# Edge messages of a graph network: the gathered row is added by VectorE, and three tiles become four deep

### What does this kernel compute?

```python
    def _L2_gnn_ref(x, edge_index, edge_attr, W, b, gamma, beta):
        ...
        row, col = (edge_index[0], edge_index[1])
        msg_in = jnp.concatenate([x[row], x[col], edge_attr], axis=-1)
        h = msg_in @ W + b
        mu = jnp.mean(h, axis=-1, keepdims=True)
        var = jnp.mean(jnp.square(h - mu), axis=-1, keepdims=True)
        h = (h - mu) * jax.lax.rsqrt(var + LN_EPS) * gamma + beta
        msg = jax.nn.relu(h)
        out = jax.ops.segment_sum(msg, row, num_segments=x.shape[0])
        return out
```

### What was edited?

The product of the identity with the gathered rows is taken out. VectorE adds the hidden product in PSUM to the gathered rows, in place in the ring, and squares, scaling, shift and relu then work on the ring's slot; so a slot is held until the message is made (`p.msg`) and no longer only until the products (`p.hmm`). Turned one-hots, turned attributes and messages have four buffers in place of two; the lags between the stages grow. The staging copy of the payload in this pass goes. The row of target numbers (`lo_rows`), broadcast to all partitions in three passes, becomes bfloat16.

```diff
-        lo_rows = dram("lo_rows", (TILES * P,))
+        lo_rows = dram("lo_rows", (TILES * P,), BF16)
...
-        lo_bc = take((4, G * P))
-        onehot_t = take((2, G * P))
+        lo_bc = take((4, G * P), BF16)
+        onehot_t = take((4, G * P))
...
-        attr_t = take((2, G * P))
-        hid = take((2, G, D))
-        msg = take((2, G, D))
+        attr_t = take((4, G * P))
+        msg = take((4, G, D))
...
-            gathers(p3, q_tab, D, pay_a_i, p3.hmm, 0, rows)
+            gathers(p3, q_tab, D, pay_a_i, p3.msg, 0, rows)
...
# ScalarE
-                    wait(act, p.hmm, s - 1)
-                    act.activation(attr_t[:, k % 2], ps[:, k % 2, :], ACT.Copy).then_inc(p.trc, 1)
-                g = s - 2
+                    wait(act, p.hmm, s - 3)
+                    act.activation(attr_t[:, k % 4], ps[:, k % 2, :], ACT.Copy).then_inc(p.trc, 1)
+                g, kk = s - 4, (k - 4) % RING
...
-                        act.activation(square[:, j, :], hidden_bank(kk)[:, j * P:(j + 1) * P], ACT.Square, accum_out=spread[:, kk, 0, j:j + 1]).then_inc(p.var, 1)
+                        act.activation(square[:, j, :], rows[:, (kk * G + j) * D:(kk * G + j + 1) * D], ACT.Square, accum_out=spread[:, kk % 4, 0, j:j + 1]).then_inc(p.var, 1)
...
-                g, kk = s - 4, (k - 4) % 4
+                g, kk = s - 6, (k - 6) % RING
...
-                        ins = act.activation(msg[:, kk % 2, j], hid[:, kk % 2, j], ACT.Relu, scale=spread[:, kk, 2, j:j + 1])
+                        ins = act.activation(msg[:, kk % 4, j], rows[:, (kk * G + j) * D:(kk * G + j + 1) * D], ACT.Relu, scale=spread[:, kk % 4, 2, j:j + 1])
...
# TensorE
-                g, (kk, gu) = s - 1, back(k, u, 1, RING)
+                g, kk = s - 2, (k - 2) % 4
...
-                    pe.wait_ge(p.got[kk], gu * (16 * G) + (p.got0 + 16 * G))
...
-                    wait(pe, p.std, g - 3)
-                    wait(pe, p.hid, g - 3)
+                    wait(pe, p.added, g - 3)
...
-                        pe.matmul(o, lhsT=attr_t[:, kk % 2, j * P:(j + 1) * P], rhs=wc[:, 2, :], start=True, stop=False)
-                        pe.matmul(o, lhsT=ident[:, :], rhs=rows[:, at:at + D], start=False, stop=False)
-                        m = pe.matmul(o, lhsT=onehot_t[:, kk % 2, j * P:(j + 1) * P], rhs=p_all[:, bass.ds(bl[j] * D, D)], start=False, stop=True)
+                        pe.matmul(o, lhsT=attr_t[:, kk, j * P:(j + 1) * P], rhs=wc[:, 2, :], start=True, stop=False)
+                        m = pe.matmul(o, lhsT=onehot_t[:, kk, j * P:(j + 1) * P], rhs=p_all[:, bass.ds(bl[j] * D, D)], start=False, stop=True)
                     m.then_inc(p.hmm, 1)
-                g, kk = s - 5, (k - 5) % RING
+                g, kk = s - 8, (k - 8) % 4
...
# VectorE
-                g, kk = s - (AHEAD + 3), (k - (AHEAD + 3)) % RING
-                done, kd = s - (AHEAD + 6), (k - (AHEAD + 6)) % 2
+                a, (ka, ua) = s - (AHEAD + 4), back(k, u, AHEAD + 4, RING)
+                g, kk = s - (AHEAD + 5), (k - (AHEAD + 5)) % RING
+                done, kd = s - (AHEAD + 9), (k - (AHEAD + 9)) % 2
...
-                if live(s, GROUPS):
-                    stage_edges(p, s, k)
...
+                if live(a, GROUPS):
+                    gathered = rows[:, ka * G * D:(ka + 1) * G * D]
+                    dve.wait_ge(p.got[ka], ua * (16 * G) + (p.got0 + 16 * G))
+                    dve.wait_ge(p.hmm, a + 1)
+                    dve.tensor_tensor(gathered, hidden_bank(ka), gathered, ALU.add).then_inc(p.added, 1)
...
-                    dve.tensor_tensor(hid[:, kk % 2], hidden_bank(kk).rearrange("p (j f) -> p j f", f=D),
-                                      gamma2[:, :].unsqueeze(1).to_broadcast([P, G, D]), ALU.mult).then_inc(p.hch, 1)
+                    dve.tensor_tensor(hidden, hidden, gamma2[:, :].unsqueeze(1).to_broadcast([P, G, D]), ALU.mult).then_inc(p.hid, 1)
```

More of the change, by code:

```diff
@@ L76, in __init__ @@
         self.zero = own["zero"]
-        self.pst = own["pst"]
+        self.pst = own.get("pst")
         self.oh = own["oh"]
@@ L95, in __init__ @@
         self.std = own["std"]
-        self.hch = own["hch"]
+        self.added = own["added"]
         self.hid = own["hid"]
@@ L244, in gnn_program @@
         rows_b = dram("rows_b", (P * 2 * TILES, ROW_B), BF16)
-        lo_rows = dram("lo_rows", (TILES * P,))
+        lo_rows = dram("lo_rows", (TILES * P,), BF16)
         pool_words = 2 * 12936
         big = sb("big", [P, pool_words])
-        work = sb("work", [P, 14720])
+        work = sb("work", [P, 15552])
         pay_a = sb("pay_a", [P, TILES, FA])
@@ L382, in gnn_program @@
         take = carver(side, 2 * TILES + TILES // 2)
-        lot_tmp = take((16, P))[0:TILES // 16]
+        lot_tmp = take((16, P), BF16)[0:TILES // 16]
         take = carver(side, NB * H)
@@ L477, in gnn_program @@
         p2 = PassSems(0, 2 * GROUPS, simple, got, 2 * per_pass)
-        p3 = MlpSems({k: sem(f"p3_{k}") for k in names + ("tr", "trc", "hmm", "var", "std", "hch", "hid", "msg")},
+        p3 = MlpSems({k: sem(f"p3_{k}") for k in ("zero", "oh", "mm", "acc", "oht", "tr", "trc", "hmm", "added", "var", "std", "hid", "msg")},
                      got, 3 * per_pass, lo_in, per_lo, attr_in_sems)
@@ L510, in run_steps @@
         def run_steps(eng, steps, unroll, lag, step):
-            for s in range(unroll):
-                step(s, s, 0)
-            with eng.Fori(1, steps // unroll) as i:
+            first = max(1, -(-lag // unroll))
+            for s in range(first * unroll):
+                step(s, s % unroll, s // unroll)
+            with eng.Fori(first, steps // unroll) as i:
                 for k in range(unroll):
@@ L962, in mlp @@
                     act.wait_ge(p.tr, s + 1)
-                    wait(act, p.hmm, s - 1)
-                    act.activation(attr_t[:, k % 2], ps[:, k % 2, :], ACT.Copy).then_inc(p.trc, 1)
-                g = s - 2
+                    wait(act, p.hmm, s - 3)
+                    act.activation(attr_t[:, k % 4], ps[:, k % 2, :], ACT.Copy).then_inc(p.trc, 1)
+                g, kk = s - 4, (k - 4) % RING
                 if live(g, GROUPS):
-                    act.wait_ge(p.hmm, g + 1)
-                    wait(act, p.hid, g - 3)
-                    kk = (k - 2) % 4
+                    act.wait_ge(p.added, g + 1)
+                    wait(act, p.hid, g * 3 - 9)
                     for j in range(G):
-                        act.activation(square[:, j, :], hidden_bank(kk)[:, j * P:(j + 1) * P], ACT.Square, accum_out=spread[:, kk, 0, j:j + 1]).then_inc(p.var, 1)
+                        act.activation(square[:, j, :], rows[:, (kk * G + j) * D:(kk * G + j + 1) * D], ACT.Square, accum_out=spread[:, kk % 4, 0, j:j + 1]).then_inc(p.var, 1)
                     act.wait_ge(p.var, g * G + G)
-                    act.activation(spread[:, kk, 1, :], spread[:, kk, 0, :], ACT.Sqrt, scale=1.0 / D, bias=eps2[:, 0:1]).then_inc(p.std, 1)
-                g, kk = s - 4, (k - 4) % 4
+                    act.activation(spread[:, kk % 4, 1, :], spread[:, kk % 4, 0, :], ACT.Sqrt, scale=1.0 / D, bias=eps2[:, 0:1]).then_inc(p.std, 1)
+                g, kk = s - 6, (k - 6) % RING
                 if live(g, GROUPS):
-                    act.wait_ge(p.hid, g + 1)
-                    wait(act, p.mm, g - 1)
+                    act.wait_ge(p.hid, g * 3 + 3)
+                    wait(act, p.mm, g - 3)
                     for j in range(G):
-                        ins = act.activation(msg[:, kk % 2, j], hid[:, kk % 2, j], ACT.Relu, scale=spread[:, kk, 2, j:j + 1])
+                        ins = act.activation(msg[:, kk % 4, j], rows[:, (kk * G + j) * D:(kk * G + j + 1) * D], ACT.Relu, scale=spread[:, kk % 4, 2, j:j + 1])
                     ins.then_inc(p.msg, 1)
-            run_steps(act, GROUPS, RING, 4, mlp)
+            run_steps(act, GROUPS, RING, 9, mlp)
             node_act(n3, 3)
@@ L1327, in mlp @@
                     pe.wait_ge(p.oht, g + 1)
-                    pe.wait_ge(p.got[kk], gu * (16 * G) + (p.got0 + 16 * G))
-                    wait(pe, p.std, g - 3)
-                    wait(pe, p.hid, g - 3)
+                    wait(pe, p.added, g - 3)
                     for j in range(G):
                         o = hidden_bank(kk)[:, j * P:(j + 1) * P]
-                        at = (kk * G + j) * D
-                        pe.matmul(o, lhsT=attr_t[:, kk % 2, j * P:(j + 1) * P], rhs=wc[:, 2, :], start=True, stop=False)
-                        pe.matmul(o, lhsT=ident[:, :], rhs=rows[:, at:at + D], start=False, stop=False)
-                        m = pe.matmul(o, lhsT=onehot_t[:, kk % 2, j * P:(j + 1) * P], rhs=p_all[:, bass.ds(bl[j] * D, D)], start=False, stop=True)
+                        pe.matmul(o, lhsT=attr_t[:, kk, j * P:(j + 1) * P], rhs=wc[:, 2, :], start=True, stop=False)
+                        m = pe.matmul(o, lhsT=onehot_t[:, kk, j * P:(j + 1) * P], rhs=p_all[:, bass.ds(bl[j] * D, D)], start=False, stop=True)
```

(37 more changed lines are left out.)

### Where does the old version spend its time?

One profiled execution on the slowest core, in us unless ns is written; L12 is line 12 of the kernel. 1 busy time (PEld: TensorE's weight loads), 2 busy tenths in 40 slices (PEclk: granted clock), 3 DMA queues, 4 the chain that ended last, 5 costly groups with the idle time before them and its releaser, 6 DMA issues. The chain is left out here.

```text
span 17018.0 us, 190312 instructions
## 1 busy us (share of the span) xinstructions
PE 6984.8 (41%) x44899; PEld 5766.2 (34%) x44900; DVE 6314.5 (37%) x21764; ACT 2068.2 (12%) x8809; POOL 10423.5 (61%) x10600
## 2 busy tenths in 40 slices
PE   3122102445544111112521111168888885666664
PEld 1011001223333000001511111157777774555554
DVE  5122202556654000002611111136666665555556
ACT  0000000000002111111100000015555552000000
POOL 4765776676663666664066666616666663666664
PEclk6555555767765555555555555558899896555555
DMA  4333347111113222222211111224444445333335
GB/s 102 115 98 106 114 135 62 48 45 45 45 46 60 64 64 65 64 62 72 77 21 17 17 17 17 17 64 130 129 128 130 128 129 104 91 91 90 90 90 90
DMA packets 1400602, 1310.76 MB, mean 77 GB/s; under 512 B 443898, under 2 KB 1092193, under 8 KB 1400001
## 3 DMA queue, kind: packets, MB, share of 16 engines
q1 hardware_dynamic: 1049351, 740.99, 17.4%
q0 software_dynamic: 335264, 554.74, 15.1%
q10 hardware_dynamic: 15778, 12.82, 0.3%
HBM read 1044.71 MB, written 263.02 MB: 77 GB/s over the span
## 5 line engine op out<-in xcount | busy, mean ns | idle before, releaser
L778 POOL DMA_INDIRECT work<-q_tab,pay_a x1760 | 1858.5, 1056 | 1218.5 <-issue 443.1
L778 POOL DMA_INDIRECT work<-h_tab,pay_a x1760 | 1676.9, 953 | 1078.9 <-issue 475.2
L778 POOL DMA_INDIRECT work<-in_x_dram,pay_a x1760 | 1722.4, 979 | 842.0 <-issue 505.1
L778 POOL DMA_INDIRECT work<-z_tab,work x1760 | 1722.0, 978 | 787.9 <-issue 513.9
L793 POOL DMA_INDIRECT rows_b<-work,big x1760 | 1696.9, 964 | 820.5 <-issue 535.6
L746 POOL DMA_INDIRECT edges_a<-work x1660 | 1659.5, 1000 | 865.0 <-issue 527.7
L1556 DVE TENSOR_TENSOR big<-big,ps 128x128 f32 (+1 forms) x5280 | 1501.7, 284 | 1729.8 <-remote 981.3
L1801 DVE TENSOR_SCALAR work<-work,iota_p 128x512 f32<-128x512 f32 (+1 forms) x1320 | 658.1, 499 | 3478.9 <-PE ps L1197 1495.1
L1559 DVE TENSOR_TENSOR work<-iota,work 128x512 bf16<-128x512 f32 (+1 forms) x880 | 596.6, 691 | 2245.6 <-remote 1764.3
L1231 PE MATMUL ps<-work 128*128 128x32 bf16 x5280 | 415.9, 192 | 2106.9 <-issue 1562.3
L1197 PE MATMUL ps<-big,work 128*128 x1760 | 362.5, 252 | 2144.6 <-issue 2077.1
(11 more groups left out here) (327 smaller groups left out, 13549.1 us busy)
## 6 DMA issues: line engine op xcount, KB each, us to landing
work<-lo_rows SPq DMA_DIRECT2D x1320, 256.0 KB
work<-edges_a SPq DMA_DIRECT2D x440, 256.0 KB
work<-in_edge_attr_dram SPq DMA_DIRECT2D x166, 640.0 KB
rows_b<-work SPq DMA_DIRECT2D x80, 550.0 KB
work<-rows_b SPq DMA_DIRECT2D x110, 400.0 KB, 3.2
work<-in_x_dram,pay_a POOLq DMA_INDIRECT x1760
rows_b<-work,big POOLq DMA_INDIRECT x1760
work<-z_tab,work POOLq DMA_INDIRECT x1760
```

Source lines behind the costliest of these rows:

```text
L778: pool.indirect_dma_start(out=ring[:, at:at + width], out_offset=None, in_=table, in_offset=bass.IndirectOffsetOnAxis(ap=pay[:, e, 1:2], a ...
```

### How fast was the old version?

| what | value |
|---|---|
| median of the timed runs | 17010.41 us |
| the profiled execution | 17019.95 us |
| its span | 17018.0 us |
| PE, PEld, DVE, ACT, POOL busy over the span | 41%, 34%, 37%, 12%, 61% |
| pass of the edge messages, DMA share and rate, 12500 to 13000 us | 0.47, 129 GB/s |
| payload copy of VectorE in that pass, mean of one | 171 ns |
| gathers of the pass, "remote" waits before them, 12000 to 14000 us | 249.1 us in 1310 gathers |
| gathers of the third pass, "remote" waits before them, whole pass | 189.8 us in 1760 gathers |

### What was expected?

TensorE sets the pace before, GpSimd after, at 5.85 us a group; gaining 0.25 to 0.3 us over 440 groups gives 110 to 130 us, plus perhaps 10 us in the attention pass: 16880 us, range 16760 to 17030.

### What happened to the run time?

New time over old: 1.0194, so slower.

The kernel after took 17335.28 us (median of 8 runs, 17314.52 to 17360.95), the kernel before 17010.47 us in the same comparison: 1.0194 times as long, 95% interval 1.0183 to 1.0205. The profiled execution has a span of 17329.4 us.

A forecast was written before the change was run, and what follows sets the result against it.

The forecast's parts named there:

- What then sets the end is GpSimd: Edge-message pass: after the change GpSimd's gathers set the pace, at 5.85 us a group.
- The 1.1 us that TensorE idles a group: Edge-message pass: TensorE's present idle time, added to 5.9 us of products at half clock, making 7.0 us a group.
- Four products fewer give at least 0.9 us a group: Edge-message pass, TensorE: removing four identity products, 0.22 us each at full clock, saves at least 0.9 us a group.
- TensorE's busy time falls to about 4 us: Edge-message pass: TensorE's busy time a group falls from 4.97 us to about 4 us.
- VectorE's addition 0.66 us, still below the pace: Edge-message pass: the 128x512 addition less a 0.17 us copy lifts VectorE from 3.73 to 4.2 us a group.
- The strongest way to the other side: half clock, about 17400 us: Edge-message pass: fewer products drop TensorE's clock to half, 7.0 us a group; any slower outcome had chance 0.16.
- The attention pass 10 us faster by halved broadcasts: Attention pass: halved broadcasts of target numbers may give some 10 us more.

### Why was the prediction wrong?

The prediction said 16880 us, a gain of 130 us, within 16760 to 17030 us. Measured were 17335 us, 325 us of loss.

- **The main cause, which it didn't see.** The sum in place is held in the ring, so a slot goes back to the gathers only when the message is made, not at the products. GpSimd's pauses become rare and long (109 of 4.8 us each in 2000 us, in place of 207 of 1.3 us). While its gathers run on, TensorE falls into crawls, in which it issues one matmul every 0.7 to 1.4 us in place of one every 0.11 us. Such stretches took 3.37 us of a group's 6.91 us after the change and 1.40 of 6.10 before. In the kernel before, the late release alone cost 3.0% (17675 against 17166 us on the same chip) and added 1.26 us of crawl to a group, of the 1.97 us that the whole change added; the other 0.7 us aren't traced to a part of the change. In the kernel after, making the gathers wait for recent products brought the time to 1.003 of before. With the gathers replaced by SyncE's plain loads of the same size from fixed rows the crawls vanished, and the pass took 1799 us in place of 3042. Why gathers hold TensorE's issue up stays open.
- **"What then sets the end is GpSimd", 5.85 us a group.** This step failed. GpSimd's gathers are 1.00 us each, a little shorter than the 1.06 before, but it stood waiting for messages for 521 of 2000 us, and the pass took 6.9 us a group. The floor was taken from its own rate, and what its gathers do to another engine was left out.
- **The 1.1 us that TensorE idles a group, carried over as it was.** The prediction added it unchanged to its price for half clock, and gave it no cause. After the change it was 2.1 us (6.9 less 4.8 busy). Here the trace of before could have told: TensorE's idle time stood under "issue", single transposes 1.4 us apart (13003.19, 13004.62, 13006.03 us) in the middle of a group. Idle time of the engine that sets the pace, with no releaser, is the first thing to explain, not a constant.
- **Four products fewer give at least 0.9 us a group.** Right: 1.16 us outside the crawls. But it was spent on 1.97 us of additional crawl.
- **TensorE's busy time falls to about 4 us.** It fell to 4.8 us (347 of 500 us, 290 gathers). A matmul record of the hidden rows took 324 ns on the mean in place of 299 to 306 ns; a single one inside the crawl from 13004 to 13015 us took 350 to 570 ns.
- **VectorE's addition 0.66 us, still below the pace.** Right: 0.69 us, and 4.1 us a group when VectorE was at last the limit, in the pass without GpSimd's gathers.
- **The strongest way to the other side: half clock, about 17400 us.** The time came near, 17335 us, by luck: the mechanism was another. The clock did fall, from 0.91 to 0.76, but behind the crawl, not ahead of it; with as few products and no gathers by GpSimd it stood at 1.00. A remedy for the clock would have been more work for TensorE; with a third product put back the clock rose to 0.82 and the kernel was no faster, 1.0245 of before in one execution, against 1.0194.
- **The attention pass 10 us faster by halved broadcasts.** It wasn't: 2581 us against 2583, at 68 GB/s in place of 90. The bytes weren't on its path.

### What carries over to other kernels?

When a buffer's release moves to a later stage, its producer's rhythm changes though its work does not: look at how long and how often the producer pauses, and at what its bursts do to the others. Before counting on a shorter engine, split its time into what the instructions take and what it stands still with no releaser; here removing work took 1.2 us a group from the first part, and the change put 2.0 us on the second, 1.3 of which the late release brings by itself. An extra wait that ties the producer to a recent stage can be worth more than the freedom it takes: here it took a loss of 1.9% to 0.3%.

### What did the runs show of the hardware?

- TensorE's issue can slow while GpSimd's indirect gathers run, down to single matmuls 1.4 us apart: of 976 crawling us in the kernel after, 964 had gather packets in them, of 458 before 435. The gathers alone don't suffice, as 80% of the other us had them before and 54% after. Nearly every crawl of the kernel after (127 of 129) ended within 2.5 us of the start of a pause of GpSimd; before it was 113 of 159. Beside plain loads by SyncE at 159 GB/s, from fixed rows, TensorE never crawled.
- In the kernel after, 81 of 128 crawls began 130 to 140 recorded matmuls and weight loads behind the end of the one before. That isn't a fixed count: with the gathers paced 134 of 172 began behind 100 to 119, and in the kernel before the counts spread from 50 to 290, 26 of 158 of them from 130 to 140. Crawls began in the transposes, the hidden products and the message sums alike. What sets them off stays open.
- It is hardly the fetching of instructions. Of the two instruction queues in the trace of the kernel after, the one with 16 KB packets moved none between 11564 and 14474 us, and the one with 8 KB packets one about every 220 us, where a crawl came about every 19 us. The Trainium skill, page "Runtime: NRT & Kernel Launch", section "Instruction fetch mechanics", gives TensorE an instruction memory of 128 KiB, refilled in blocks of 16 KiB. The size of the first queue's 61 packets, 16384 bytes each, agrees with that; which engine they serve no run here shows.
- Every timed run comes with the granted clock from its records, so no run here shows whether TensorE would crawl with nothing recorded. The Trainium skill, page "NOTIFIC — the notification-queue block", section "7.1 Overflow: three behaviours, one of which stalls the engine", says that the block that writes such records holds its producers back when its inside is full; that would be one candidate, and no run here tests it.
